# mLSTM in a fused two-layer kernel: the causal mask kept in PSUM by signed row products, and its prologue rearranged

## Chip, cores and metric

The kernel runs as one program on one core of a Trainium2 chip. The metric is the device time of one execution in microseconds (us), as the median over several executions. Where and how long the engines work is read from one profiled execution.

Engines are named as the profile names them: PE (TensorE matmuls), PEld (its weight loads), DVE (VectorE), ACT (ScalarE), POOL (GpSimd), SP (SyncE, which here only issues transfers; SPq and ACTq are the queues of SP and ACT).

## The reference, cut to what matters

Two layers are applied to x of shape (16, 128, 128): attention and a quantised feed-forward block, then an mLSTM and a mixture of experts (MoE), each with a layer norm in front and a residual behind. The change lies in and around the mLSTM. It takes the normalised x as q and the context as k and v, with 8 heads of 16 columns:

```python
ig = x @ igate_kernel + igate_bias          # x is [q, k, v] side by side
fg = x @ fgate_kernel + fgate_bias
# for each of 16 batches and 8 heads, S = 128 positions:
log_fg = jax.nn.log_sigmoid(fg)
cs = jnp.concatenate([jnp.zeros((1, 1), q.dtype), jnp.cumsum(log_fg, axis=0)], axis=0)
fg_mat_full = cs - cs.T
ltr = jnp.tril(jnp.ones((S, S), bool))
log_D = jnp.where(ltr, fg_mat_full[1:, 1:], -jnp.inf) + ig.T
max_log_D = jnp.max(log_D, axis=-1, keepdims=True)
D = jnp.exp(log_D - max_log_D)
C = (q @ (k.T / jnp.sqrt(DH))) * D
normalizer = jnp.maximum(jnp.abs(C.sum(-1, keepdims=True)), jnp.exp(-max_log_D))
out = C / (normalizer + EPS) @ v
```

The exponent log_D - max_log_D is, above the mask, a sum of one number per column (`gain`, ig minus cs) and one per row (`peak`, the running maximum of gain, with a minus sign).

## The kernel before

The program is five blocks of code one after another: preparation, attention, feed-forward (`ffn_phase`), mLSTM (`mlstm_phase`, in two blocks: a prologue and a loop), MoE. All five engines meet at the end of each block. Inside a block each engine runs a list written by hand in a fixed order, and waits on semaphores. `order.then` adds an instruction and waits for it; `order.add` does not wait.

Layouts hold one batch of 128 positions on 128 partitions. A number that needs more than 16 bits is split in parts: fp32 operands of the big products in a high and a low fp16 half, `peak` and `gain` in `NSPLIT` = 3 bf16 parts.

The feed-forward block ends with ACT making the high halves of the expert weights (`moe_hi`) and then of the values: `v2[:, 0]` from `ctx_sb`, 2048 elements per partition. In the middle of that block the step of the second quantisation is found: DVE takes the maximum over `hmax` (L1596), PE spreads it over the partitions (`widest(1)`), DVE goes on in `scales(1)` (L1558). Meanwhile POOL fills `rowW` and `rowX` with ones and builds `spread` by three `affine_select` (L1501), and SP issues 24 transfers that stack the context's halves in `kS`: `stack_part` issues one transfer per head, of 16 partitions.

The mLSTM prologue first makes the gate weights' halves `gk2` on DVE, turns the biases (`gb_turned`), finishes the layer norm, and PE transposes the normalised x (`qT2`, halves made by ACT and DVE). The halves of q are stacked in `qS` by 24 transfers from three queues (SP 12, POOL 8, ACT 4). PE forms the gates, DVE scales them into `gates` (four instructions, L1851), PE transposes both kinds (L1905). Then a chain follows on DVE and ACT: log-sigmoid by Exp and Ln, a scan to `csum`, `gain`, a scan to `peak`, `guard`, and the three parts of `peak`; POOL makes the three parts of `gain`. SP and ACT send each part to one row of `rowX` and `rowW`.

The loop runs over the batches b = 0..15, with two groups g of four heads (a 128x512 tile each). Per batch:

- PE `exponents(b)`: for each g a mask product (`identb` times `future`, 512 columns) that opens one of `RING` = 3 banks `psA`, then eight products with 6 rows of `rowW` and `rowX`;
- PE `scores(b)`: eight products of 48 rows into `psS` (3 banks); PE `values(b - 2)`: 24 products into `psN`;
- ACT `decays(b)`: Exp of both psA tiles; `high(b, g)`: the fp16 high half of `cmat`; `sums(b - 2)`: psN to `num`;
- DVE `weigh(b, g)`: scores times decay; `squares(b - 3)`, `mean_squares(b - 4)`; behind batches 3, 6, 9 and 12 one `low_weights` for the MoE;
- POOL: the low half of `cmat`, for each g.

## Time and profile before

| what | value |
|---|---|
| median of 3 runs | 517.16 us (517.08 to 519.4) |
| the profiled execution, its device time | 516.8 us |
| its span in the trace | 515.0 us |
| PE busy, share of the span | 415.2 us, 81% |
| DVE busy | 395.2 us, 77% |
| ACT busy | 360.1 us, 70% |
| POOL busy | 285.5 us, 55% |
| feed-forward block, in the span | 293 to 334 us |
| mLSTM prologue | 334.4 to 357 us |
| mLSTM loop and tail | 357 to 419 us |

A block's time is set by whichever engine comes last to its end. Inside a block, the idle time of an engine says nothing by itself: it must be asked what ended it. The starts below are microseconds from the start of the span.

### The profile page before, as it was taken

The numbers are of one execution on the slowest core, as the hardware profiler recorded it, in microseconds if no ns is written. First come the engines' busy times: TensorE is split into PE (matmuls) and PEld (weight loads), VectorE is DVE, ScalarE is ACT, GpSimd is POOL, SyncE is SP. The second block draws the span as 40 slices with busy tenths as digits, with TensorE's granted clock in tenths as the row PEclk, the third lists the DMA queues.
The fourth block names the chain that finished last, engine by engine and source line by source line (L and its number), as shares of the span: only waits on it lengthen the run. The fifth ranks groups of instructions, "written<-read, shape, count | busy, mean of one in ns | idle before, by whom it ended". The sixth has DMA issues, their size and how long they took to land. (4 is left out here: it accounts for less than half of the span.)

```text
span 515.0 us, 14922 instructions
## 1 busy us (share of the span) xinstructions
PE 415.2 (81%) x5703; PEld 316.8 (62%) x5715; DVE 395.2 (77%) x942; ACT 360.1 (70%) x676; POOL 285.5 (55%) x327
## 2 busy tenths in 40 slices
PE   6337887999999999999998574462999318999996
PEld 5226777888888888888886421250555214566664
DVE  7986586898888888898988598863677787666665
ACT  4586595989899898989884477743888435655553
POOL 3542686757677767767452145035898430667562
PEclk9767998999999999999999955755555557999999
DMA  8400700000000000000000061014000000000000
GB/s 201 134 1 1 181 2 3 1 3 3 3 0 0 2 3 1 0 0 3 4 3 1 3 99 26 0 30 110 3 3 2 2 0 1 0 3 22 22 17 26
DMA packets 19251, 11.83 MB, mean 23 GB/s; under 512 B 10064, under 2 KB 17128, under 8 KB 19192
## 3 DMA queue, kind: packets, MB, share of 16 engines
q1 hardware_dynamic: 18220, 10.07, 8.6%
q0 software_dynamic: 384, 0.60, 0.6%
q8 instruction: 38, 0.62, 0.5%
q10 hardware_dynamic: 588, 0.36, 0.3%
q14 instruction: 21, 0.17, 0.1%
HBM read 6.64 MB, written 1.05 MB: 15 GB/s over the span
## 5 line engine op out<-in xcount | busy, mean ns | idle before, releaser
L852 POOL TENSOR_TENSOR gprob<-gprob 128x512 f16<-128x512 f32 x64 | 76.4, 1210 | 56.2 <-ACT gprob L1148 56.1
L2194 POOL TENSOR_TENSOR inter<-inter 128x512 f16<-128x512 f32 x30 | 34.7, 1157 | 23.7 <-ACT inter L2246 23.7
L1148 ACT CAST gprob<-gprob 128x512 f16<-128x512 f32 x64 | 38.0, 617 | 14.0 <-DVE gprob L1235 14.0
L1235 DVE SCALAR_TENSOR_TENSOR gprob<-psG,prob 128x512 f32<-128x512 f32 x64 | 41.1, 683 | 6.2 <-issue 3.8
L1227 DVE TENSOR_REDUCE negmax<-aux 128x4 bf16<-128x512 f32 x64 | 41.6, 683 | 2.3 <-PE aux L960 1.7
L1932 POOL TENSOR_TENSOR cmat<-cmat 128x512 f16<-128x512 f32 x32 | 39.7, 1265 | 4.8 <-ACT cmat L2006 4.8
L2239 ACT ACTIVATE act_g<-psEG 128x512 f32<-128x512 f32 x32 | 19.1, 597 | 30.7 <-PE psEU L2361 30.2
L2324 DVE TENSOR_TENSOR prod<-act_g,psEU 128x512 f32<-128x512 f32 x32 | 22.0, 687 | 23.1 <-ACT act_g L2239 22.9
L1129 ACT ACTIVATE qT<-aux,biasT 128x128 f32<-128x128 f32 x124 | 35.4, 373 | 4.9 <-PE aux L937 4.9
L1172 ACT ACTIVATE prob<-psS 128x512 f32<-128x512 f32 x64 | 34.9, 602 | 4.6 <-PE psS L978 4.5
L1005 PE MATMUL psV<-vx,gprob 128*128 128x65 f16 x768 | 34.3, 195 | 4.5 <-issue 2.0
L970 PE MATMUL psS<-qT,kT 64*128 64x128 f32 x512 | 36.3, 281 | 0.0
L1005 PEld LDWEIGHTS psV<-vx,gprob 128*128 128x128 f16 x768 | 29.6, 98 | 10.3 <-issue 5.5
L2032 DVE SCALAR_TENSOR_TENSOR cmat<-psMS,decay 128x512 f32<-128x512 f32 x32 | 20.6, 685 | 18.0 <-ACT decay L2001 17.9
L1018 PE MATMUL aux<-woT,attT 128*128 128x128 f32 x256 | 32.7, 280 | 1.0 <-ACT attT L1142 1.0
L970 PEld LDWEIGHTS psS<-qT,kT 64*128 64x128 f32 x512 | 31.1, 188 | 1.7
L1018 PEld LDWEIGHTS aux<-woT,attT 128*128 128x128 f32 x256 | 30.0, 192 | 1.3 <-ACT attT L1142 1.3
L1142 ACT COPY attT<-aux 128x512 f32<-128x512 f32 x32 | 18.7, 586 | 16.3 <-PE aux L1013 16.3
L2361 PE MATMUL psEG<-xTe,moe_w 128*128 128x512 f16 x108 | 30.0, 387 | 0.0
L2361 PE MATMUL psEU<-xTe,moe_w 128*128 128x512 f16 x108 | 29.9, 386 | 0.0
L1244 DVE TENSOR_TENSOR att<-psV,rsum 128x256 f32<-128x256 f32 x64 | 27.2, 425 | 3.3
L937 PE MATMUL aux<-xT,wT 128*128 (+1 forms) x372 | 27.0, 225 | 2.7 <-PEq L331 2.7
(367 smaller groups left out, 1186.6 us busy)
## 6 DMA issues: line engine op xcount, KB each, us to landing
kS<-ctxT SPq DMA_DIRECT2D x24, 64.0 KB, 2.3
out_dram<-x_sb SPq DMA_DIRECT2D x4, 256.0 KB, 2.4
qS<-qT SPq DMA_DIRECT2D x12, 64.0 KB, 2.9
raw<-in_L_xattn_Wq_dram SPq DMA_DIRECT2D x1, 512.0 KB, 10.2
raw<-in_L_xattn_Wk_dram SPq DMA_DIRECT2D x1, 512.0 KB, 6.9
raw<-in_L_xattn_Wv_dram SPq DMA_DIRECT2D x1, 512.0 KB, 6.9
raw<-in_L_xattn_Wo_dram SPq DMA_DIRECT2D x1, 512.0 KB, 6.5
w<-in_L_ffn_w_dram SPq DMA_DIRECT2D x2, 256.0 KB, 3.0
```

Source lines behind the costliest of these rows:

```text
L852: nc.gpsimd.tensor_tensor(side(gprob2[:, pair, 1], z), side(gprob[:, pair], z), side(gprob2[:, pair, 0], z), ALU.subtract).then_inc(gplo_r ...
L970: mm_(psS[odd][:, j], kT[rows_of(h), par, h // 2], qT[rows_of(h), par, h // 2], start=(j == 0), stop=False, skip_group_check=True)
L1005: mm = mm_(v[:, j * (DK + 1):(j + 1) * (DK + 1)], gprob2[:, u // 2, p_part, HG * (u % 2) + j], vx2[:, par, v_part, h], start=(j == 0 and p ...
L1018: mm = mm_(into, attT[:, c], woT[:, c], start=(c == 0), stop=(c == CH - 1))
L1129: ins = nc.scalar.activation(qT[:, par, c], frm[:, j], ACT.Identity, bias=biasT[:, c:c + 1])
L1148: nc.scalar.copy(side(gprob2[:, pair, 0], z), side(gprob[:, pair], z)).then_inc(gphi_ready, 1)
L1172: nc.scalar.activation(prob[:, u // 2, HG * (u % 2):HG * (u % 2) + HG], psS[u % 2][:], ACT.Exp, scale=DK ** -0.5 / W_UP ** 2).then_inc(pro ...
L1227: v.tensor_reduce(negmax[:, u], psM[u // 2][u % 2][:], AX.X, ALU.max, negate=True).then_inc(negmax_ready, 1)
L1235: v.scalar_tensor_tensor(out=side(gprob[:, pair], z), in0=psG[z][:], scalar=1e-6 * G_UP, in1=side(prob[:, pair], z), op0=ALU.max, op1=ALU. ...
L1932: nc.gpsimd.tensor_tensor(cmat2[:, b % 3, 1, g], cmat[:, b % 2, g], cmat2[:, b % 3, 0, g], ALU.subtract).then_inc(clo_ready, 1)
L2194: nc.gpsimd.tensor_tensor(inter2[:, ring, 1], inter[:, ring], inter2[:, ring, 0], ALU.subtract).then_inc(lo_ready, 1)
L2361: mm = mm_(banks[bank][:], w2[:, kind, w_part, e], xT2[:, x_part, TG * t:TG * t + TG], start=(w_part + x_part == 0), stop=(w_part == 1))
```

## The change

Six edits in one:

1. **Mask kept in PSUM.** `psA` is now one bank per group g, held over the whole loop. A mask product opens it only for b = 0 and b = 8 (for b = 0 already in the prologue). For the other batches `exponents(b)` adds 12 rows: the 6 of batch b and 6 with the opposite sign that take away batch b - 1. It therefore waits until both `decays` of batch b - 1 have read. The signed parts `less_peak3` (DVE) and `less_gain3` (POOL) are made at the prologue's end, and SP sends them by six transfers at the loop's start; PE waits for them ahead of `exponents(1)`.
2. **Values.** Both halves of `v2` are made by POOL at the end of the attention block: two memsets, a cast and a subtraction. ACT's cast, POOL's memsets in the prologue and its subtraction in the loop go.
3. **Gate weights.** `gk2` and `gb_turned` are made by DVE in the feed-forward block, between the maximum and `scales(1)`.
4. **Gates' chain.** The forget gates come first and are transposed alone. One table set serves Exp and Ln. The scan to `csum` takes `low` and `soft` directly.
5. **Parts.** Each part of `peak` and `gain` is sent as soon as it stands; the third part is one subtraction that rounds to bf16; `guard` comes after the parts of `peak`.
6. **Stacks.** `stack_part` issues one transfer for two heads (32 partitions). `kS` and `qS` have a fourth place, the low halves again, so the scores use 64 rows. `rowW` and `rowX` grow from 4096 to 4608 elements. `psS` has 4 banks.

```diff
-STACK = 3 * HW1
+STACK = 4 * HW1
...
+            order.add(nc.gpsimd.memset(v2[:, 0, :, :, HW1:], 1.0))
+            order.add(nc.gpsimd.memset(v2[:, 1, :, :, HW1:], 0.0))
+            order.then(nc.gpsimd.tensor_copy(v2[:, 0, :, :, 0:HW1], by_head))
+            order.add(nc.gpsimd.tensor_tensor(v2[:, 1, :, :, 0:HW1], by_head, v2[:, 0, :, :, 0:HW1], ALU.subtract))
...
     for c in chunks:
-        for a in range(2):
-            row = HW1 * (2 * c + a)
-            at = 64 * a + HW1 * place
-            eng.dma_start(dest[at:at + HW1, c], halves[row:row + HW1, part]).then_inc(sem, 16)
+        eng.dma_start(dest[place:P:4, c], halves[2 * HW1 * c:2 * HW1 * c + 2 * HW1, part]).then_inc(sem, 16)
...
-            nc.scalar.copy(ahead["v2"][:, 0, :, :, 0:HW1], ctx_sb[:].rearrange("p b (h e) -> p b h e", h=H1))
...
             v.tensor_reduce(top[:, 1:2], hmax[:], AX.X, ALU.max).then_inc(top_ready, 1)
+            dve.wait_ge(later["gate_in"], 16 * 4)
+            flat_gk, gk2 = later["gk"][:].rearrange("p s k h -> p s (k h)"), later["gk2"]
+            order.then(v.tensor_scalar(gk2[:, 0], flat_gk, W_UP, None, ALU.mult))
+            order.add(v.scalar_tensor_tensor(out=gk2[:, 1], in0=flat_gk, scalar=W_UP, in1=gk2[:, 0], op0=ALU.mult,
+                                             op1=ALU.subtract))
+            order.add(v.tensor_copy(later["gb_turned"][:].rearrange("p k (r j) -> p k r j", r=2),
+                                    later["gb"][:].rearrange("p k (j r) -> p k r j", r=2)))
             scales(1)
...
-            nc.scalar.preload_act_table(ACT.Exp)
+            nc.scalar.preload_act_table_set(EXP_LN)
...
-            nc.scalar.preload_act_table(ACT.Exp)
+            act.wait_ge(ahead["rows_set"], 2)
+            for part in range(NSPLIT):
+                act.wait_ge(gain_parts, part + 1)
+                act.dma_start(rows_of(rowW, NSPLIT + part, 0), gain3[:, part]).then_inc(gain_in, 16)
             act.wait_ge(guard_psum, 1)
...
-            order.then(v.tensor_tensor(low[:], low[:], soft[:], ALU.subtract))
-            order.then(v.tensor_tensor_scan(csum[:], ones[:], low[:], 0.0, ALU.mult, ALU.add))
-            v.tensor_tensor(gain[:], psF[:, 0], csum[:], ALU.subtract).then_inc(gain_ready, 1)
+            order.then(v.tensor_tensor_scan(csum[:], low[:], soft[:], 0.0, ALU.add, ALU.subtract))
+            dve.wait_ge(gatesT_psum, 2)
+            v.tensor_tensor(gain[:], psF[0][:, 0], csum[:], ALU.subtract).then_inc(gain_ready, 1)
...
+        @block.sync
+        def _(sp):
+            for part in range(NSPLIT):
+                sp.dma_start(rows_of(rowX, 2 * NSPLIT + part, 1), less_peak3[:, part]).then_inc(old_in, 16)
+                sp.dma_start(rows_of(rowW, 3 * NSPLIT + part, 1), less_gain3[:, part]).then_inc(old_in, 16)
...
-                for g in range(G):
-                    n = G * b + g
-                    after(pe, d_ready, n - RING + 1)
-                    mm_(psA[n % RING][:], identb[:], future[:].unsqueeze(1).to_broadcast([P, GH, P]), start=True,
-                        stop=False, skip_group_check=True)
+                s, c = divmod(b, HALF)
+                fresh = c == 0
+                after(pe, d_ready, G * b)
+                if fresh and b:
+                    for g in range(G):
+                        mask(pe, g)
                 if b == 0:
                     pe.wait_ge(peak_in, 16 * NSPLIT)
                     pe.wait_ge(gain_in, 16 * NSPLIT)
+                if b == 1:
+                    pe.wait_ge(old_in, 16 * 2 * NSPLIT)
```

The order of instructions at three places follows; a count behind a row means as many alike in a row.

DVE in the feed-forward block, before, from the maxima of the hidden values (`hmax`) through `scales(1)`:

```order
L1594 TENSOR_REDUCE hmax<-hid 128x1 x16
L1596 TENSOR_REDUCE top<-hmax 128x1
L1558 TENSOR_REDUCE topall<-psFR 128x1
L1559 TENSOR_SCALAR step<-topall 128x1
L1561 RECIPROCAL inv<-step 128x1
```

The same place of the change:

```order
L1599 TENSOR_REDUCE hmax<-hid 128x1 x16
L1601 TENSOR_REDUCE top<-hmax 128x1
L1604 TENSOR_SCALAR gk<-gk 128x48
L1605 SCALAR_TENSOR_TENSOR gk<-gk 128x48
L1607 COPY gb_turned<-gb 128x16
L1563 TENSOR_REDUCE topall<-psFR 128x1
L1564 TENSOR_SCALAR step<-topall 128x1
L1566 RECIPROCAL inv<-step 128x1
```

The three gate instructions now stand between the maximum and `topall`.

SP from the stack of q's halves to the end of the mLSTM, before:

```order
L1428 DMA qS<-qT 16x2048 x12
L1779 DMA rowX<-peak 4x32x128 x3
L1757 UNCONDITIONAL_BRANCH
L2172 UNCONDITIONAL_BRANCH
L2176 DMA out_dram<-x_sb 128x4x128 x4
```

The same place of the change (L1771 ends the prologue, L1936 starts the loop's block):

```order
L1434 DMA qS<-qT 32x2048 x8
L1796 DMA rowX<-peak 4x32x128 x3
L1771 UNCONDITIONAL_BRANCH
L1936 UNCONDITIONAL_BRANCH
L1939 DMA rowX<-less_peak 4x32x128
L1940 DMA rowW<-less_gain 4x32x128
L1939 DMA rowX<-less_peak 4x32x128
L1940 DMA rowW<-less_gain 4x32x128
L1939 DMA rowX<-less_peak 4x32x128
L1940 DMA rowW<-less_gain 4x32x128
```

Eight transfers stand where twelve stood, and six new ones stand behind the block's boundary.

PE from the gates' transposes (`psMF`) through batches 0 and 1, before:

```order
L1905 MATMUL psMF<-ident,gates 128x128 x2
L1908 MATMUL psME<-ident,guard 128x128
L1757 UNCONDITIONAL_BRANCH
L1939 UNCONDITIONAL_BRANCH
L1948 MATMUL psMA<-future,identb 128x512 x2
L1956 MATMUL psMA<-rowX,rowW 128x128 x8
L1968 MATMUL psMS<-qS,kS 128x128 x8
L1948 MATMUL psMA<-future,identb 128x512 x2
L1956 MATMUL psMA<-rowX,rowW 128x128 x8
L1968 MATMUL psMS<-qS,kS 128x128 x8
```

The same place of the change:

```order
L1916 MATMUL psMF<-ident,gates 128x128 x2
L1768 MATMUL psMA<-future,identb 128x512 x2
L1922 MATMUL psME<-ident,guard 128x128
L1771 UNCONDITIONAL_BRANCH
L1954 UNCONDITIONAL_BRANCH
L1975 MATMUL psMA<-rowX,rowW 128x128 x8
L1986 MATMUL psMS<-qS,kS 128x128 x8
L1975 MATMUL psMA<-rowX,rowW 128x128 x8
L1986 MATMUL psMS<-qS,kS 128x128 x8
```

The first mask products stand in the prologue, and the loop's second batch has none.

## Rows read from the trace of the kernel before

**Rows 1.** One microsecond by engine; behind POOL's share the granted clock (PEclk).

```profile
432.00:433.00 1.00, 1.00 (x6) 0.44 (x5) 0.93 (x3) 0.99 (x3) 0.00 (x0) 0.88 0.00 0
```

**Rows 2.** Timeline of the loop: start, duration, engine, line, operation, count.

```profile
395.95 1.08 ACT L2001 ACTIVATE decay<-psMA 128x512 f32<-128x512 f32 x2
397.25 0.61 PE L1956 MATMUL psMA<-rowX,rowW 6*128 6x128 bf16 x8
398.00 2.27 POOL L1932 TENSOR_TENSOR cmat<-cmat 128x512 f16<-128x512 f32 x2 [0.36 <-ACT cmat L2006]
398.33 0.81 PE L1978 MATMUL psMN<-v,cmat 128*128 128x17 f16 x24
398.60 1.08 ACT L2001 ACTIVATE decay<-psMA 128x512 f32<-128x512 f32 x2
```

**Rows 3.** Timeline of the attention block's end.

```profile
283.29 2.27 POOL L852 TENSOR_TENSOR gprob<-gprob 128x512 f16<-128x512 f32 x2 [2.73 <-ACT gprob L1148]
292.50 0.27 DVE L1265 TENSOR_REDUCE rowmax<-x_sb 128x1 f32<-128x128 f32 x1
```

**Rows 4.** POOL's groups by shape: count, then busy us and mean ns of one.

```profile
L882 POOL TENSOR_SCALAR turns<-arg 128x512 f32<-128x512 f32 x14 | 8.6, 618 | 1.3
L1926 POOL TENSOR_TENSOR v<-ctx_sb,v 128x2048 f16<-128x2048 f32 x1 | 3.9, 3909 | 3.6 <-SPq L1910 3.6
L1492 POOL MEMSET rowW<- 128x4096 bf16 x1 | 3.5, 3511 | 17.6 <-DVE xq L1586 17.6
```

**Rows 5.** Timeline of the feed-forward block around the second step.

```profile
313.09 3.77 POOL L1501 TENSOR_SCALAR_AFFINE_SELECT spread<-spread 128x1024 bf16<-128x1024 bf16 x3
314.85 0.17 DVE L1596 TENSOR_REDUCE top<-hmax 128x1 f32<-128x16 f32 x1
315.90 0.29 DVE L1558 TENSOR_REDUCE topall<-psFR 128x1 f32<-128x128 f32 x1 [0.89 <-PE psFR L1646]
```

**Rows 6.** Timeline from the feed-forward block into the mLSTM prologue.

```profile
331.97 0.84 DVE L1620 BATCH_NORM_STATS2 bnst<-x_sb 128x6 f32<-128x128 f32 x4
332.31 1.89 ACT L1549 CAST v<-ctx_sb 128x2048 f16<-128x2048 f32 x1
334.49 0.20 DVE L1833 TENSOR_SCALAR gk<-gk 128x48 f16<-128x48 f32 x1 [1.67 <-PEq L1476]
334.85 0.99 DVE L1836 COPY gb_turned<-gb 128x16 f32<-128x16 f32 x1
334.87 0.94 POOL L1787 MEMSET v<- 128x128 f16 x1
```

**Rows 7.** Timeline of the prologue, from the gates to the peak.

```profile
346.09 0.67 DVE L1851 SCALAR_TENSOR_TENSOR gates<-psMI,gb_turned 128x64 f32<-128x64 f32 x4 [1.54 <-PE psMI L1881]
346.81 0.69 PE L1905 MATMUL psMF<-ident,gates 128*128 128x128 f32 x2 [0.76 <-DVE gates L1851]
348.51 1.28 ACT L1817 ACT_TABLE_LOAD   x1
350.15 0.29 DVE L1860 TENSOR_TENSOR low<-low,soft 128x128 f32<-128x128 f32 x1 [2.00 <-ACT soft L1817]
351.26 0.42 DVE L1864 TENSOR_TENSOR_SCAN peak<-zeros,gain 128x128 f32<-128x128 f32 x1
```

**Rows 8.** Timeline from the parts of the peak into the loop.

```profile
353.60 2.57 ACTq L1825 DMA_DIRECT2D rowW<-gain  x3
353.94 1.87 SPq L1779 DMA_DIRECT2D rowX<-peak  x3
357.27 1.01 PE L1948 MATMUL psMA<-future,identb 128*128 128x512 bf16 x2 [4.73 <-PEq L1757]
359.17 0.61 PE L1956 MATMUL psMA<-rowX,rowW 6*128 6x128 bf16 x8 [0.89 <-DMA rowW<-gain]
362.28 1.08 ACT L2001 ACTIVATE decay<-psMA 128x512 f32<-128x512 f32 x2
```

**Rows 9.** One low half of the expert weights beside POOL.

```profile
377.56 2.19 DVE L2049 SCALAR_TENSOR_TENSOR moe_w<-moe_w 128x1152 f16<-128x1152 f32 x1
```

More of the change, by code:

```diff
@@ L216, in attention_phases @@
     with ExitStack() as loop:
[L217 removed]
+        attention_loop(nc, T, sb, loop, x_sb, ctx_sb, ctxT2, identb, ident, bnst, mv, later, steps, places, **buf)
 def prepare_phase(nc, T, sb, scope, x_sb, ctx_sb, ctxT2, ident, identb, bnst, mv, rstd, steps,
@@ L1484, in _ @@
                              .to_broadcast([P, H1])).then_inc(w_in, 16)
-            for place, part in enumerate((0, 0, 1)):
+            for place, part in enumerate((0, 0, 1, 1)):
                 stack_part(sp, ahead["kS"], ctxT2, place, part, ahead["kS_in"])
@@ L1746, in mlstm_phase, with rows_of, mask @@
     qS_in, qS_lo_in = sem("ml_qS_in"), sem("ml_qS_lo_in")
-    peak_in, gain_in = sem("ml_peak_in"), sem("ml_gain_in")
-    def place(b):
-        return HALF * (b % 2) + b // 2
-    def rows_of(a, row):
-        return a[row:row + 97:32].rearrange("k j b q -> k (j b) q")
+    peak_in, gain_in, old_in = sem("ml_peak_in"), sem("ml_gain_in"), sem("ml_old_in")
+    psA = [scope.enter_context(nc.psum_tensor(f"psMA{i}", [P, GH, P], F32)) for i in range(G)]
+    def rows_of(a, row, first):
+        return a[row:row + 97:32, first:first + HALF].rearrange("k c j q -> k (c j) q")
+    def mask(pe, g):
+        nc.tensor.matmul(psA[g][:], identb[:], future[:].unsqueeze(1).to_broadcast([P, GH, P]), start=True,
+                         stop=False, skip_group_check=True)
     with ExitStack() as prep, nc.Block() as block:
@@ L1817, in _ @@
             nc.scalar.activation(soft[:], soft[:], ACT.Ln, bias=1.0).then_inc(soft_ready, 1)
-            nc.scalar.preload_act_table(ACT.Exp)
+            act.wait_ge(ahead["rows_set"], 2)
+            for part in range(NSPLIT):
+                act.wait_ge(gain_parts, part + 1)
+                act.dma_start(rows_of(rowW, NSPLIT + part, 0), gain3[:, part]).then_inc(gain_in, 16)
             act.wait_ge(guard_psum, 1)
-            nc.scalar.activation(eguard[:].rearrange("p s r j c -> p (s r j c)"), psE[:], ACT.Exp,
+            nc.scalar.activation(eguard[:].rearrange("p r b j -> p (r b j)"), psE[:], ACT.Exp,
                                  scale=-1.0).then_inc(eg_ready, 1)
-            act.wait_ge(ahead["rows_set"], 2)
-            act.wait_ge(gain_parts, 1)
-            for part in range(NSPLIT):
-                act.dma_start(rows_of(rowW, NSPLIT + part), gain3[:, part]).then_inc(gain_in, 16)
         @block.vector
@@ L1841, in _ @@
             order.add(v.memset(zeros[:], 0.0))
-            order.add(v.memset(ones[:], 1.0))
             for t in range(4):
@@ L1848, in _ @@
             dve.wait_ge(gate_psum, 1)
[L1849 to L1853 removed]
+            for k in (1, 0):
+                for r in range(2):
+                    v.scalar_tensor_tensor(out=gates[:, k, r], in0=psI[:, :, k, r], scalar=1.0 / W_UP,
+                                           in1=gb_turned[:, k, GH1 * r:GH1 * r + GH1].unsqueeze(1)
+                                           .to_broadcast([P, B, GH1]),
@@ L1863, in _ @@
+            v.tensor_tensor(gain[:], psF[0][:, 0], csum[:], ALU.subtract).then_inc(gain_ready, 1)
             dve.wait_ge(gain_ready, 1)
             order.then(v.tensor_tensor_scan(peak[:], zeros[:], gain[:], MASKED, ALU.add, ALU.max))
-            v.tensor_tensor(guard[:], csum[:], peak[:], ALU.add).then_inc(guard_ready, 1)
-            dve.wait_ge(guard_ready, 1)
-            for part in range(NSPLIT):
-                v.tensor_copy(peak3[:, part], peak[:]).then_inc(parts_ready, 1)
-                dve.wait_ge(parts_ready, part + 1)
-                if part < NSPLIT - 1:
-                    order.then(v.tensor_tensor(peak[:], peak[:], peak3[:, part], ALU.subtract))
+            v.tensor_copy(peak3[:, 0], peak[:]).then_inc(parts_ready, 1)
@@ L1910, in mlstm_phase @@
     with ExitStack() as loop, nc.Block() as block:
-        psA = [loop.enter_context(nc.psum_tensor(f"psMA{i}", [P, GH, P], F32)) for i in range(RING)]
         psS = [loop.enter_context(nc.psum_tensor(f"psMS{i}", [P, GH, P], F32)) for i in range(RING)]
@@ L2000, in decays @@
                     after(act, c_ready, n - G + 1)
-                    nc.scalar.activation(decay[:, g], psA[n % RING][:], ACT.Exp).then_inc(d_ready, 1)
+                    nc.scalar.activation(decay[:, g], psA[g][:], ACT.Exp).then_inc(d_ready, 1)
             def high(b, g):
@@ L2071, in _ @@
                                               op0=ALU.mult, op1=ALU.max))
-            for odd in range(2):
-                fs = factor[:, odd::2].rearrange("p c (j r) -> p c j r", r=2)
-                order.add(v.tensor_tensor(fs, fs, eguard[:, odd].rearrange("p r j c -> p c j r"), ALU.max))
-            order.sync()
+            fs = factor[:].rearrange("p b (j r) -> p b j r", r=2)
+            order.then(v.tensor_tensor(fs, fs, eguard[:].rearrange("p r b j -> p b j r"), ALU.max))
             order.then(v.tensor_scalar(factor[:], factor[:], 1e-6, 1e18, ALU.add, ALU.min))
```

112 lines of the change are left out of this document (57 added, 55 removed).

## The prediction, made before the changed kernel was run

> **What bounds the kernel now.** I read the windows by stage first, then the timeline of each stage that the change touches, asking of each wait what ended it.
>
> The loop has ACT in front. Its two decays start at 395.95 and again at 398.60, so a batch takes 2.65 us [rows 2]. In that time ACT works 1.08 us on decays, then on two casts and a sum. PE's exponents start at 397.25 and its values at 398.33, so exponents with scores take 1.08, and the values 0.81 [rows 2]. With two masks of 1.01 us [rows 8] PE fills its time too, but works ahead of ACT through three psA banks: exponents that started at 397.25 were ready well before the decays of 398.60. POOL is busy 2.27 of each 2.65 [rows 2]. So taking masks off PE gives the loop nothing; it must only not harm it.
>
> The blocks' boundaries and the prologue are chains in which one engine after another waits, and there each operation taken out counts in full. The MoE behind them is PE-bound, and its clock is granted at full 2.4 GHz only from about 432.2 on; before that it is the lower level, 1.2 GHz [rows 1].
>
> **Part by part**, as shifts of the end.
>
> *Attention's end, +0.2.* POOL is done at 285.56, DVE at 292.77 [rows 3]. POOL gets two memsets, a cast and a subtraction. The same subtraction took 3.91 [rows 4]. A memset took at most 0.94 [rows 6]; two back to back I take at 1.3. The cast has no row; by POOL's one-input operation at 0.62 for 512 elements it is at most 2.5 for 2048 [rows 4], and as a part of the 0.62 is fixed I take 2.1. The sum with handovers is 7.4, so POOL ends at 293.0, 0.2 behind DVE. Bounds: 0, and +2.5 if the cast takes as long as the subtraction.
>
> *Gate weights in the feed-forward block, +0.9.* DVE ends the maximum at 315.02 and starts `topall` at 315.90, when PE has delivered [rows 5]. In those 0.88 us the three instructions fit if nothing holds them: the first two take 0.36 from start to start, the third some 0.2 [rows 6]. But the copy of 16 elements took 0.99 and ended at 335.84, just as POOL's memset of 335.81 ended [rows 6]; and a DVE instruction with two SBUF inputs took 2.19 beside POOL [rows 9]. At 315.0 POOL is in its three `affine_select`, 1.26 each [rows 5], and they come 0.9 later than before, as each row memset grows by an eighth of 3.51 [rows 4]: from about 313.97 to 317.74. If one of them is waited for once, the cost is 0.56 + 1.26 - 0.88 = 0.94, which I take as 0.9. Bounds: 0, and +2.1 if the copy comes behind the last of them (317.95 instead of 315.90).
>
> By the Trainium skill, "SBUF — State Buffer", section "SBUF: two separate sides", DVE and GpSimd share a port pair as an exclusive lock, which a one-input DVE operation in a two-port mode takes against any GpSimd work and a two-input one only against GpSimd work that reads SBUF. The copy and the 2.19 us agree. By that rule each of the three instructions can be held here, and the cost would lie at the upper bound, not at mine.
>
> *Boundary to the mLSTM, -1.4.* DVE is done at 332.81, ACT at 334.20 because of the cast of 1.89 [rows 6], and the new block's first row starts at 334.49. Without the cast ACT is done at 332.4, DVE is last, and the block starts 1.39 earlier.
>
> *Gate weights out of the prologue, -1.4.* From 334.49 to 335.84 DVE does nothing else [rows 6]; the layer norm then starts at once. PE's products with the context start at once too and are done just as the first transposes are due, so I count no loss there. The `ones` memset is too short to count.
>
> *Forget gates first, -0.5.* Two of four gate instructions (0.67 [rows 7]) and one of two transposes (0.69 together, each over 0.35) leave the chain: 0.33 and some 0.2.
>
> *Tables, -1.3.* The load ahead of Ln took 1.28, with the handover behind it [rows 7]. The one behind Ln was hidden.
>
> *Subtraction, -0.3.* 0.29 and its handover [rows 7].
>
> *Parts and the new transfers, +0.3.* Let Q be the end of the peak's scan, 351.68 before [rows 7]. Before, SP issued from Q+2.26, 0.62 each, the last at Q+3.5 [rows 8]; exponents(0) ran at Q+7.49, 4.0 behind that, and decays(1) at Q+10.6 [rows 8]. Now the parts stand at about Q+0.4, Q+1.25 and Q+1.7, so exponents(0) come at Q+5.7, 1.8 earlier. But exponents(1) wait for six more transfers, which SP issues only behind the boundary. ACT sends its last part of the gain by about Q+2.4 and then makes `eguard`, to Q+3; the loop's block started 1.1 behind ACT's last issue (356.17 to 357.27 [rows 8]), other boundaries take 0.3, so I take 0.7: Q+3.7. Five issues of 0.62 later the sixth starts, Q+6.8. Landing: 4.0 at most, as before, and two thirds of it, 2.6, if the queue is free of q's stack; I take 3.4. Then exponents(1) run at Q+10.2 and decays(1) at Q+10.9, 0.3 later than before. Everything that the early parts won is lost in this wait. Bounds: -1.0 and +1.2. Behind that wait stand PE's whole list and through it ACT's decays.
>
> The stack of q moves a third more bytes in two thirds of the issues. It is due only by exponents(0), and up to some 2 us of lateness there is covered by the same wait.
>
> *Loop, 0.* exponents(b) now start behind decays(b - 1): 0.61 plus handovers of 0.1. ACT needs 2.65 - 1.08 = 1.57 until its next decays, so 0.86 is left over. PE's list without masks is 1.9 of 2.65. At b = 8 masks of 1.01 come between: 1.01 + 0.61 + 0.1 = 1.72 against 1.57, +0.15 once. One instruction fewer behind the loop gives that back. The cover is ACT's casts; without it each batch costs up to 0.7 more.
>
> *Clock in the MoE, +0.2.* Everything arrives earlier, the rise need not. Each microsecond by which it comes later within the MoE costs about half of one. Bounds: -0.4 and +1.6.
>
> Sum: 0.2 + 0.9 - 1.4 - 1.4 - 0.5 - 1.3 - 0.3 + 0.3 + 0.2 = -3.3. Against the profiled execution's 516.8 (515.0 of span and 1.8 around it) this is 513.5. The median of the runs, 517.16, stands 0.36 above it, so as a median I forecast 513.8.
>
> **Rivals.**
>
> *Bigger gain.* The six transfers land before exponents(1) are due, and POOL holds DVE nowhere. Then decays(1) come at Q+5.7+0.61+2.5 = Q+8.8, 2.1 earlier than in my sum, and the 0.9 goes: 510.8 to 511.7. For it: a free queue. Against it: six issues of 0.62 from a boundary that cannot come before Q+3 already end at Q+6.7, and exponents(1) would be due at Q+7.4.
>
> *Collisions.* POOL is late at attention's end and DVE is held to the upper bound in the feed-forward block: +2.3 and +1.2 over my terms, or one of them with a late clock: 515.5 to 517.3, no change. For it: the 0.99 us copy.
>
> *The early parts do not help.* q's stack, now heavier, still fills the queues when the parts are issued, and their transfers with the six behind them land 1.5 to 2 late: 515.3 to 515.8. For it: exponents(0) had to wait 4.0 behind the last issue before.
>
> *Slower: the single bank puts PE and ACT in series.* values(b - 2) stand ahead of exponents(b + 1) on PE and wait for POOL, which is busy 2.27 of 2.65. If POOL's low half comes so late that PE is not free when the decays end, exponents start late and ACT waits. It decides from about 1.3 us of lateness per batch, 0.86 of it cover; to end above 519.7 it must cost 5.9 over 14 batches, 0.42 each. Against it: POOL's low half is ready 4.3 behind the start of its batch's decays (395.95 to 400.27 [rows 2]), and the values that need it come due behind the next decays, exponents and scores, at 2.65 + 1.08 + 1.08 + 0.1 = 4.9. For it: that slack is only 0.6, on an engine that DVE can hold, as above.
>
> **How the numbers follow.** My own case, 512.0 to 515.3: 0.48. Bigger gain 0.17, collisions 0.15, late parts 0.12, series 0.08. The likeliest time is 513.8. To leave out no more than 2 in 10 the range goes from 511.2, inside the bigger gain, to 516.8, inside the collisions. A measurement here tells about 0.5% from no change, 2.6 us: faster means below 514.57. That takes most of my case (0.42), the bigger gain (0.17) and a little of the rest (0.03): 0.62. Slower is the series case with little besides, 0.07, and the rest, 0.31, is the same.
>
> **What the new profile would show.** Right: POOL's subtraction ends near 293.0; `topall` 1.7 to 2.0 behind the end of the maximum instead of 0.9; the mLSTM's first DVE row is a layer norm row, straight behind the last statistics; no table load between Exp and Ln; exponents(0) some 1.8 earlier behind the peak, and PE then idle 2 to 3 us ahead of exponents(1), ended by a transfer; decays every 2.65 us. Wrong: PE idle in the loop ahead of exponents with ACT waiting for psA; DVE instructions of 16 elements that take over 1 us; a clock that rises more than 12 us into the MoE.

## The result, and the profile after

| | before | changed |
|---|---|---|
| median of the first comparison | 518.26 us (4 runs) | 511.81 us (510.9 to 513.51, 4 runs) |
| the profiled execution: time, span | 516.8, 515.0 us | 510.9, 509.2 us |
| from attention's end to the end of the span | 222.23 us | 218.58 us |

The first comparison's ratio (changed over before) is 0.988, with a 95% interval of 0.984 to 0.992. Two more comparisons of the same code (below) gave 0.994 (0.992 to 0.996) with 8 and with 12 runs: 514.17 beside 517.1, and 513.8 beside 516.86, so 2.9 and 3.1 us. The kernel before, too, stood higher in the first comparison (518.26, two of its four runs at 519.4) than in the later ones. The forecast was 513.8.

I read the two traces from milestone to milestone, because the changed kernel's first trace is ahead of the old one before any changed line has run. Attention's end (the end of the last `rowmax`):

```profile
284.15 2.10 POOL L928 CAST v<-ctx_sb 128x2048 f16<-128x2048 f32 x1
286.34 3.92 POOL L929 TENSOR_TENSOR v<-ctx_sb,v 128x2048 f16<-128x2048 f32 x1
...
290.35 0.27 DVE L1274 TENSOR_REDUCE rowmax<-x_sb 128x1 f32<-128x128 f32 x1
```

DVE ends at 290.62, 2.15 earlier than in [rows 3]. POOL ends at 290.26, 0.36 before DVE, so the values' halves cost nothing here. The feed-forward block around the second step:

```profile
311.81 3.78 POOL L1507 TENSOR_SCALAR_AFFINE_SELECT spread<-spread 128x1024 bf16<-128x1024 bf16 x3
312.70 0.17 DVE L1601 TENSOR_REDUCE top<-hmax 128x1 f32<-128x16 f32 x1
312.79 0.22 DVE L1604 TENSOR_SCALAR gk<-gk 128x48 f16<-128x48 f32 x1
313.05 0.21 DVE L1605 SCALAR_TENSOR_TENSOR gk<-gk 128x48 f16<-128x48 f32 x1
313.18 1.13 DVE L1607 COPY gb_turned<-gb 128x16 f32<-128x16 f32 x1
314.21 0.28 DVE L1563 TENSOR_REDUCE topall<-psFR 128x1 f32<-128x128 f32 x1
```

From `top` to `topall` it is 1.51 where [rows 5] have 1.05. The two instructions on the weights pass; the copy ends at 314.31, with the second select (311.81 + 2 x 1.26 = 314.33). Then the boundary and the gates' chain:

```profile
330.27 0.84 DVE L1632 BATCH_NORM_STATS2 bnst<-x_sb 128x6 f32<-128x128 f32 x4
331.43 0.38 DVE L1391 BATCH_NORM_AGGREGATE mv<-bnst 128x2 f32<-128x6 f32 x4 [0.32 <-PEq L1482]
331.84 0.17 DVE L1398 TENSOR_SCALAR rstd<-mv 128x16 f32<-128x16 f32 x1
...
341.63 0.62 DVE L1861 SCALAR_TENSOR_TENSOR gates<-psMI,gb_turned 128x64 f32<-128x64 f32 x4 [1.54 <-PE psMI L1893]
...
343.88 0.42 DVE L1870 TENSOR_TENSOR_SCAN csum<-low,soft 128x128 f32<-128x128 f32 x1 [0.72 <-ACT soft L1836]
...
344.67 0.42 DVE L1874 TENSOR_TENSOR_SCAN peak<-zeros,gain 128x128 f32<-128x128 f32 x1
```

The mLSTM starts 0.32 behind the last statistics instead of 1.68, straight with the layer norm, and from `gates` to the peak's scan it is 3.04 instead of 5.17 [rows 6, 7]: no table load, one transpose, no subtraction. From the peak into the loop:

```profile
339.38 8.08 SPq L1434 DMA_DIRECT2D qS<-qT  x8
...
340.54 0.59 SPq L1434 DMA_DIRECT2D qS<-qT  x1
...
344.05 1.69 SPq L1434 DMA_DIRECT2D qS<-qT  x1
...
347.56 1.88 SPq L1796 DMA_DIRECT2D rowX<-peak  x3
350.18 0.53 SPq L1939 DMA_DIRECT2D rowX<-less_peak  x1
...
352.80 0.61 PE L1975 MATMUL psMA<-rowX,rowW 6*128 6x128 bf16 x8 [5.37 <-DMA rowX<-peak]
353.06 0.53 SPq L1940 DMA_DIRECT2D rowW<-less_gain  x1
...
353.42 1.08 ACT L2019 ACTIVATE decay<-psMA 128x512 f32<-128x512 f32 x2 [5.39 <-PE psMA L1975]
...
355.71 0.61 PE L1975 MATMUL psMA<-rowX,rowW 12*128 12x128 bf16 x8 [1.76 <-DMA rowW<-less_gain]
356.32 1.09 ACT L2019 ACTIVATE decay<-psMA 128x512 f32<-128x512 f32 x2 [0.33 <-PE psMA L1975]
```

The columns are start, duration, engine and line, as before. Here the forecast went wrong. The first part of the peak stood at about 345.4, but SP issued it at 347.56: its eight transfers of q's stack had taken 8.08 us to issue. The row of eight hides that they are uneven, so two of them stand alone above: the early ones took 0.47 to 0.66 each, the last three 1.47, 1.69 and 1.68, though all move 128 KB. The windows of two microseconds show what was different (last three numbers: clock, busy share of the transfer engines, GB/s):

```profile
341.00:343.00 2.00, 1.55 (x27) 1.04 (x23) 1.03 (x6) 0.00 (x0) 1.99 (x5) 0.50 0.90 273
...
345.00:347.00 2.00, 0.05 (x1) 0.05 (x1) 1.86 (x7) 0.00 (x0) 1.68 (x5) 0.50 0.96 270
347.00:349.00 2.00, 0.43 (x1) 0.13 (x1) 0.38 (x1) 0.28 (x1) 0.27 (x1) 0.50 0.82 244
349.00:351.00 2.00, 0.00 (x0) 0.00 (x0) 0.00 (x0) 0.00 (x0) 0.00 (x0) 0.50 0.30 63
```

From 341 until about 349 the transfer engines are nearly full with q's stack (from 339 to 341 their share is 0.26). Behind it the row transfers go by at a share of 0.3, and from 349 to 351 no compute engine does anything. Last, the middle of the loop, where the mask is made anew for b = 8, and the MoE's clock:

```profile
371.63 2.20 DVE L2067 SCALAR_TENSOR_TENSOR moe_w<-moe_w 128x1152 f16<-128x1152 f32 x1
...
372.04 1.09 ACT L2019 ACTIVATE decay<-psMA 128x512 f32<-128x512 f32 x2
...
373.19 1.04 PE L1768 MATMUL psMA<-future,identb 128*128 128x512 bf16 x2 [0.73 <-ACT decay L2019]
...
375.75 1.09 ACT L2019 ACTIVATE decay<-psMA 128x512 f32<-128x512 f32 x2
```

The step to the decays of b = 8 takes 3.71, but not because of the masks: the kernel before takes 3.70 at the same place (377.97 to 381.67), where DVE has a low half of the expert weights in hand (2.20 here, 2.19 in [rows 9]) and ACT waits for `cmat` behind it. So the new masks fell into a step that was long anyway.

```profile
426.00:427.00 1.00, 1.00 (x5) 0.37 (x4) 0.93 (x3) 0.99 (x3) 0.00 (x0) 0.67 0.00 0
```

A granted clock of 0.67 over this microsecond, between the levels 0.5 and 1, puts the rise at 426.7; it was at 432.2 in [rows 1]. That is 5.6 earlier for a MoE that starts 6.06 earlier (first transpose 416.15 for 422.21), so the rise moved with the work to within half a microsecond. It doesn't always: in the ten traces of the table below it comes 9.6 to 12.2 behind that transpose, and the time from decays(15) to the end goes with it, from 113.62 to 114.59.

### The profile page after: what moved, and what is told of

Read it like the earlier page. It is cut to its first block and busy times, and to the rows that moved or that the text cites. A ratio compares the mean times of both kernels' runs of the same rounds, so it can differ in the third digit from the quotient of the medians.

```text
span 509.2 us, 14852 instructions
## 1 busy us (share of the span) xinstructions
PE 402.8 (79%) x5675; PEld 314.1 (62%) x5687; DVE 395.1 (78%) x939; ACT 356.0 (70%) x673; POOL 288.8 (57%) x326
## 3 DMA queue, kind: packets, MB, share of 16 engines
HBM read 6.64 MB, written 1.05 MB: 15 GB/s over the span
```

## The experiments

All start from the changed kernel. Times of single traces are compared from attention's end on, by the distances in the table at the end of this section.

**The same code again** (no edit), and later once more on the chip of the best version.

> The changed kernel once more. Theory A (the 2.15 us by which its profile was ahead already at the end of the attention block are chance, from where TensorE's clock rose at that block's start): the last row maximum of the attention block ends anywhere between 290.6 and 292.8 in this profile, and from there to the mLSTM's second pair of decays the distance stays 65.7 us, within 0.3. Theory B (the change itself speeds the part ahead of it, through other addresses in SBUF): the row maximum ends at 290.6 again. Time about 0.7 to 1.2% under the kernel before, in either.

> The changed kernel again, on the same chip as the next. The first comparison gave a ratio of 0.988, the repeat 0.994. If the changed code is worth the 3.6 that the two traces show outside of attention, the ratio is 0.991 to 0.995; if it is worth all of the first difference, 0.987 to 0.989.

Measured: 514.17 (8 runs; 0.994) and 513.8 (12 runs; 0.994, 0.992 to 0.996). Attention ended at 291.27 and 292.37; from there to the end it took 219.03 and 219.33, where the first trace had 218.58. So the changed code is worth 2.9 to 3.7, and the rest of the first difference comes from ahead of it and from the runs of the kernel before. What differs there is the granted clock (behind POOL's share) early in attention. Windows of 50 to 54 us, of before, of the first changed trace and of the last repeat:

```profile
50.00:54.00 4.00, 3.59 (x40) 3.62 (x41) 0.77 (x2) 1.14 (x4) 2.56 (x7) 0.58 0.53 139
```

```profile
50.00:54.00 4.00, 3.70 (x68) 3.41 (x65) 1.90 (x4) 2.29 (x8) 3.25 (x9) 1.00 0.73 181
```

```profile
50.00:54.00 4.00, 3.99 (x47) 4.00 (x48) 0.69 (x1) 1.53 (x6) 2.83 (x8) 0.63 0.61 153
```

The first of these ends attention at 292.77, the second at 290.62, the third at 292.37. All fourteen traces agree: the three with 1.00 here end it at 290.6 to 291.3, the eleven with 0.57 to 0.64 at 292.3 to 296.6. What decides the dip stays open.

**The mask not kept.** One mask product per batch again, three banks, no signed rows; all else of the change stays.

```diff
-    RING = 4
+    RING = 3
...
-                sp.dma_start(rows_of(rowX, 2 * NSPLIT + part, 1), less_peak3[:, part]).then_inc(old_in, 16)
-                sp.dma_start(rows_of(rowW, 3 * NSPLIT + part, 1), less_gain3[:, part]).then_inc(old_in, 16)
...
-                if fresh and b:
+                if b:
                     for g in range(G):
-                        mask(pe, g)
+                        after(pe, d_ready, G * b + g - RING + 1)
+                        mask(pe, (G * b + g) % RING)
```

> The changed kernel with a mask product for each batch and group and three psA banks, as before, and without the rows of opposite sign and their six transfers; all else as changed. My theory (keeping the mask in PSUM gains nothing in the loop and costs the wait for the six transfers): decays(1) start 2.5 us behind decays(0) instead of 2.9, the 14 steps behind them take 39.0 us as before, and the end comes 0.4 us earlier than in the changed kernel, too little for the times to tell. Rival (fewer columns on TensorE is what pays): the steps get longer without it and the end comes over 1 us later.

Measured: 513.85 (0.993, 0.991 to 0.996), the same as with signed rows. The loop from decays(1) to decays(15) takes 38.97 with its masks and 38.96 to 39.00 without. In the trace decays(1) come 2.48 behind decays(0), where the changed kernel has 2.90, 3.22 and 3.46. So the title's edit gains nothing in the loop and costs 0.4 to 1.0 at its head; the medians are too coarse to show this (513.85 for 514.17). The whole distance from attention's end is 218.61, under both repeats but not under the first trace, as the clock in the MoE rose later here (11.2 behind its first transpose).

**The six new transfers from two queues.** SP issues the three of the peak, ACT those of the gain.

```diff
-                sp.dma_start(rows_of(rowW, 3 * NSPLIT + part, 1), less_gain3[:, part]).then_inc(old_in, 16)
...
+            for part in range(NSPLIT):
+                act.dma_start(rows_of(rowW, 3 * NSPLIT + part, 1), less_gain3[:, part]).then_inc(old_in, 16)
```

> The changed kernel with the six transfers of opposite sign shared: SP sends the three of the peak, ACT the three of the gain, ahead of its first decays. If exponents(1) wait for SP's issuing (0.53 to 0.58 each, six in a row), the last one is issued 1.7 us earlier, the wait goes, and decays(1) start 2.5 us behind decays(0): 0.4 us gained. If they wait for the transfers' own way (2.7 us from the last issue), the same times: no gain beyond what the issue gives. If ACT's issuing delays decays(0), the gain is lost.

Measured: 513.5 (0.993, 0.990 to 0.995), decays(1) 3.02 behind decays(0). The trace is of the slowest of the seven runs (519.4), whose attention ended at 296.64.

```profile
357.26 1.73 SPq L1939 DMA_DIRECT2D rowX<-less_peak  x3
357.27 2.09 ACTq L2030 DMA_DIRECT2D rowW<-less_gain  x3
...
363.32 0.61 PE L1974 MATMUL psMA<-rowX,rowW 12*128 12x128 bf16 x8 [1.86 <-DMA rowW<-less_gain]
```

All six are issued by 359.36, and exponents(1) still wait until 363.32. Counted from the first of the six issues that is 6.06, where the changed kernel's three traces have 5.53, 5.68 and 5.94. The issues are not the limit.

**Halved transfers, on one queue and on two.** Both kernels leave out the other half of the subtraction, so their results are wrong for group 1 from batch 1 on; they serve for this wait alone.

```diff
-                sp.dma_start(rows_of(rowX, 2 * NSPLIT + part, 1), less_peak3[:, part]).then_inc(old_in, 16)
+                sp.dma_start(rows_of(rowX, 2 * NSPLIT + part, 1)[0:2], less_peak3[0:P // 2, part]).then_inc(old_in, 16)
```

> The changed kernel with only the first half of each of the six signed-row transfers (64 of 128 pieces; the other half of the subtraction is left out, so group 1 is wrong from batch 1 on). If exponents(1) wait for a stream that takes its time by bytes or pieces: the six take 1.8 us less and decays(1) come 2.5 behind decays(0), like the kernel before. If each transfer costs a fixed time whatever its size: 2.9 to 3.2 as in the changed kernel.

> The changed kernel with the six signed-row transfers both halved (as old_half, group 1 loses its subtraction) and issued from two queues (as split_old). Halving alone and splitting alone left decays(1) 3.0 to 3.2 behind decays(0). If both the issues (six at 0.57 on one queue) and the transfers' own stream (some 0.6 each of 32 KB) end at the same time, so that taking away one leaves the other, both together give 2.5. If it is a latency that neither changes: 3.0 to 3.2.

Measured: one run each, 513.13 and 515.25. Decays(1) come 3.21 and 3.01 behind decays(0), both where the changed kernel has it (2.90 to 3.46); exponents(1) start 6.14 and 6.11 behind the first of the six issues. The first with one queue, the second with two:

```profile
354.79 0.51 SPq L1940 DMA_DIRECT2D rowW<-less_gain  x1
...
358.16 0.61 PE L1975 MATMUL psMA<-rowX,rowW 12*128 12x128 bf16 x8 [2.06 <-DMA rowW<-less_gain]
```

```profile
353.66 1.77 SPq L1939 DMA_DIRECT2D rowX<-less_peak  x3
...
359.77 0.61 PE L1974 MATMUL psMA<-rowX,rowW 12*128 12x128 bf16 x8 [1.86 <-DMA rowW<-less_gain]
```

Half the bytes take the same time. So the wait is not for issues, and not for one stream that all bytes share; the theory of two limits that end together falls too. It would be too much to say that bytes don't count, and the windows show why. In the one-queue trace the transfer engines are at a share of 0.15 to 0.17 from 354 to 357, with 18 to 32 GB/s; in the third trace of the changed kernel it is 0.27 to 0.28 over the same microseconds, with 57 to 61 GB/s. A halved transfer fills two rows instead of four, each still from 32 pieces of 256 bytes, and it kept about half as much of the engines busy for as long. That is what one would see if the engines share a transfer out by rows: then halving left the work of each engine that took part as it was. Whether the pieces or bytes of one row set the time is therefore untested; it needs a run with shorter rows, or with the same pieces in more rows.

**q's stack lighter, first way.** The fourth place is zeroed by POOL and 4 of the 16 transfers go.

```diff
-            sp.wait_ge(qlo_ready, 4)
-            stack_part(sp, qS, qT2, 3, 1, qS_in, range(0, GH - 2))
...
+            g.memset(qS[:], 0.0).then_inc(q_zeroed, 1)
```

> The changed kernel with q's stack filled in three of its four places, as before: the fourth place is zero from one memset on POOL while it is idle, so four of 16 transfers of 128 KB go, and the small product of the two low halves is left out, as it was before the change. Theory (the peak's parts are late because SP's queue and the transfer engines are full of q's stack: SP's eight issues took 8.1 us and the row transfers began at 347.56, 2.5 us behind the end of the peak's scan): SP is free 1.5 to 2 us sooner, exponents(0) come 1.3 to 1.8 us earlier against the peak's scan, the boundary too, and about 1.5 us of it reach the end. Rival (the parts' own way of 5.2 us from SP's first issue sets it, or the barrier behind eguard): under 0.5 us.

Measured: 519.44 (1.003, 1.001 to 1.006), slower. The memset itself held the chain:

```profile
334.04 7.01 DVE L1398 TENSOR_SCALAR rstd<-mv 128x16 f32<-128x16 f32 x1
334.10 6.92 POOL L1806 MEMSET qS<- 128x8192 f16 x1
```

Sixteen elements on DVE took 7.01 us beside POOL's memset. The Trainium skill, "SBUF — State Buffer", section "SBUF: two separate sides", has it that the shared port pair goes to one of the two for its whole instruction; this trace agrees. Behind that the experiment still told something: the peak's first part was issued 0.76 behind the scan's start instead of 2.9 to 3.5. Exponents(0), however, came 7.2 behind the scan's end, only 0.5 to 0.9 sooner than in the changed kernel. An earlier issue alone is not yet an earlier landing.

**q's stack lighter, second way.** The zeros come from a tile that POOL has set anyway (`coefT`), by four transfers during the feed-forward block.

```diff
+            nothing = later["coefT"][:].bitcast(F16)
+            for c in range(GH1):
+                sp.dma_start(ahead["qS"][3:P:4, c], nothing[2 * HW1 * c:2 * HW1 * c + 2 * HW1]).then_inc(ahead["qS_zero"], 16)
...
-            stack_part(sp, qS, qT2, 3, 1, qS_in, range(0, GH - 2))
```

> The changed kernel with the fourth place of qS zeroed by four transfers in the feed-forward block, so that q's stack is 12 transfers in the prologue instead of 16 (the product of low halves with low halves is left out, as before the change). If q's stack is what delays the parts (the changed kernel issued the first part of the peak 2.5 behind the end of its scan, and the transfer engines were full until then): the stack drains a quarter sooner, some 2 us; SP issues the first part 1.0 to 2.0 sooner; exponents(0) and decays(0) come 1.0 to 1.8 sooner behind the gates (10.0 to 11.0 instead of 11.8 to 12.2), and the end comes 1.0 to 1.8 sooner. If the wait is a fixed latency of the parts' transfers: decays(0) stay at 11.8 to 12.2 behind the gates and the time stays at 511.5 to 514.

Measured: 512.49 (0.990, 0.987 to 0.993).

```profile
341.66 5.03 SPq L1437 DMA_DIRECT2D qS<-qT  x6
...
347.70 1.88 SPq L1802 DMA_DIRECT2D rowX<-peak  x3
...
353.57 0.61 PE L1980 MATMUL psMA<-rowX,rowW 6*128 6x128 bf16 x8 [3.88 <-DMA rowW<-gain]
...
357.22 0.61 PE L1980 MATMUL psMA<-rowX,rowW 12*128 12x128 bf16 x8 [2.50 <-DMA rowW<-less_gain]
```

Decays(0) come 10.29 behind the gates instead of 11.8 to 12.2, and 7.25 behind the peak's scan instead of 8.75 to 9.20, as the first theory said. But decays(1) are now 3.65 behind decays(0): part of what the lighter stack wins is lost again in the wait for the six signed rows. The two costs stand one behind the other. The theory also said that the end comes 1.0 to 1.8 sooner, and this trace doesn't bear that out: from attention's end it takes 219.05, as long as the changed kernel (218.58 to 219.33). Some 0.5 goes in the feed-forward block (1.75 and 17.87 in the table for 1.50 and 17.63), and some 0.9 behind the loop, where the clock rises 12.2 behind the MoE's first transpose instead of 9.6 to 10.5. The median is lower than in both repeats, though on another chip.

**All together, twice.** The lighter stack, masks per batch, and the copy of the biases on ACT:

```diff
-            order.add(v.tensor_copy(later["gb_turned"][:].rearrange("p k (r j) -> p k r j", r=2),
-                                    later["gb"][:].rearrange("p k (j r) -> p k r j", r=2)))
...
+            nc.scalar.copy(later["gb_turned"][:].rearrange("p k (r j) -> p k r j", r=2),
+                           later["gb"][:].rearrange("p k (j r) -> p k r j", r=2))
```

> As q_zero, and without signed rows (a mask product for every batch, six transfers fewer), and with the turned copy of the gate biases made by ACT. If the six new transfers hold exponents(1) behind q's stack: decays(0) to decays(1) in 2.5 instead of 2.9 to 3.2; with the stack's gain decays(1) 12.5 to 13.5 behind the gates instead of 14.7 to 15.4. If the copy held by POOL is what widened the gap at the second step: the maximum of the block starts 1.1 behind the maximum of its core instead of 1.5. In sum 1.9 to 2.7 under the changed kernel, ratio to the kernel before about 0.988 to 0.990. Rival, the loop needs the masks off PE: batches over 2.65 and no gain.

> The same kernel as best2 beside the changed kernel. From attention's end to the end of the span best2 took 215.6 and the changed kernel 218.6 and 219.0; if that is the whole difference, best3 is 2.9 to 3.4 under the changed kernel of this call and its decays(1) come 12.3 behind the gates; if best2 only had a lucky clock in attention, they differ by less than 1.

Measured: 510.11 (0.986, 0.983 to 0.989) and 510.81 (0.989, 0.987 to 0.992), the second beside 513.8 for the changed kernel on the same chip. In the second trace:

```profile
347.30 2.44 ACTq L1844 DMA_DIRECT2D rowW<-gain  x3
347.46 1.88 SPq L1803 DMA_DIRECT2D rowX<-peak  x3
...
352.59 0.61 PE L1969 MATMUL psMA<-rowX,rowW 6*128 6x128 bf16 x8 [3.13 <-DMA rowW<-gain]
```

Exponents(0) come 5.5 behind the end of the peak's scan (347.12), exponents(1) wait for nothing, and from the scan's start to decays(1) it is 9.0 and 9.2 instead of 11.7 to 12.7. This kernel beats both: 3.0 under the changed one on the same chip, and nearly all of it lies between the peak's scan and decays(1). The copy on ACT adds little. Against the changed kernel it takes 0.45 out of the gap at the second step, but DVE's next two large instructions (`hid`, 128x512) then start deeper inside the selects and take 1.87 where the changed kernel had 1.34 and the kernel before 0.91, and from `topall` to `rstd` it is 0.2 to 0.4 more. Against the lighter stack alone, which had lost 0.5 here, the two stretches are 0.5 to 0.7 shorter, so there it gives back what that version lost:

```profile
316.55 1.87 DVE L1623 TENSOR_SCALAR hid<-hid,inv 128x512 f32<-128x512 f32 x2
```

The same pair in the kernel before:

```profile
316.62 0.91 DVE L1602 TENSOR_SCALAR hid<-hid,inv 128x512 f32<-128x512 f32 x2
```

**The values' halves back** on ACT at the feed-forward block's end and on POOL in the mLSTM.

```diff
+            nc.scalar.copy(later["v2"][:, 0, :, :, 0:HW1], ctx_sb[:].rearrange("p b (h e) -> p b h e", h=H1))
...
+            order.add(g.memset(v2[:, 0, :, :, HW1:], 1.0))
+            order.add(g.memset(v2[:, 1, :, :, HW1:], 0.0))
```

> The changed kernel with edit 2 undone: the values' high half on ACT at the feed-forward block's end, memsets in the prologue, the low half on POOL in the loop. If the boundary to the mLSTM waited for ACT's cast: from the maximum of the second step (topall) to the layer norm's scale (rstd) of the mLSTM 1.4 longer than in the changed kernel. If DVE is last there anyway: under 0.3 longer.

```profile
333.33 0.38 DVE L1384 BATCH_NORM_AGGREGATE mv<-bnst 128x2 f32<-128x6 f32 x4 [1.61 <-PEq L1475]
333.74 0.91 DVE L1391 TENSOR_SCALAR rstd<-mv 128x16 f32<-128x16 f32 x1
```

Measured: one run, 515.04. The boundary's gap is 1.61 again, 1.29 more than without the cast. There is also a cost that I had not foreseen: POOL's memsets now hold `rstd` for 0.91 instead of 0.17, and the gates come 0.73 later. Moving the values is worth 2.0 at these two places. The whole distance is 2.9 longer than the mean of the changed kernel's three; the rest lies in the wait for the parts and behind the loop, where identical code varies as well.

**The gate weights back** in the prologue.

```diff
+            order.then(v.tensor_scalar(gk2[:, 0], flat_gk, W_UP, None, ALU.mult))
+            v.scalar_tensor_tensor(out=gk2[:, 1], in0=flat_gk, scalar=W_UP, in1=gk2[:, 0], op0=ALU.mult,
+                                   op1=ALU.subtract).then_inc(gk_ready, 1)
+            order.then(v.tensor_copy(gb_turned[:].rearrange("p k (r j) -> p k r j", r=2),
```

> The changed kernel with edit 3 undone (gate weights and turned biases made in the prologue). If they cost there what the kernel before shows: from topall to the layer norm's scale 1.4 longer than in the changed kernel, and the maximum to topall 1.05 instead of 1.51: in sum 0.9 longer. If PE's products or transfers in the prologue are last anyway, the gates come at the same distance and nothing is lost.

```profile
332.92 0.20 DVE L1845 TENSOR_SCALAR gk<-gk 128x48 f16<-128x48 f32 x1 [0.32 <-PEq L1482]
...
333.42 0.16 DVE L1848 COPY gb_turned<-gb 128x16 f32<-128x16 f32 x1
333.62 0.38 DVE L1391 BATCH_NORM_AGGREGATE mv<-bnst 128x2 f32<-128x6 f32 x4
```

Measured: one run, 514.7. In the prologue the three take 0.70, not 1.39: with no memset beside it the copy needs 0.16. The gap at the second step is 1.06 instead of 1.5, but the `hid` pair behind it takes 1.75 instead of 1.34. In the kernel before, with the same gap, it took 0.91: there POOL's selects had started 1.76 ahead of `top`, and with the longer row memsets of edit 6 they start 0.9 ahead of it. So far as the table goes, 1.01 - 0.45 = 0.56 is lost, not 0.9.

Edits 4 and 5 were not undone, and of edit 6 only q's stack was made lighter. What is said of the rest is read from the traces before and after the change.

The distances, worked out from the starts in each trace (us):

| kernel | top to topall | topall to rstd | rstd to gates | gates to peak | peak to decays(0) | to decays(1) | to decays(15) | to the end | attention's end to the end |
|---|---|---|---|---|---|---|---|---|---|
| before | 1.05 | 20.39 | 9.80 | 5.17 | 8.53 | 2.49 | 38.96 | 113.76 | 222.23 |
| changed | 1.51 | 17.63 | 9.79 | 3.04 | 8.75 | 2.90 | 39.00 | 113.88 | 218.58 |
| again | 1.50 | 17.63 | 9.79 | 3.04 | 9.15 | 3.22 | 38.96 | 113.66 | 219.03 |
| third time | 1.49 | 17.63 | 9.79 | 3.04 | 9.20 | 3.46 | 38.96 | 113.68 | 219.33 |
| mask per batch | 1.49 | 17.63 | 9.79 | 3.04 | 8.95 | 2.48 | 38.97 | 114.17 | 218.61 |
| lighter stack | 1.75 | 17.87 | 9.79 | 3.04 | 7.25 | 3.65 | 38.97 | 114.59 | 219.05 |
| all together, first | 1.06 | 17.86 | 9.79 | 3.04 | 6.74 | 2.48 | 38.95 | 113.62 | 215.62 |
| all together, second | 1.06 | 18.05 | 9.79 | 3.03 | 6.51 | 2.49 | 38.97 | 113.93 | 216.13 |
| values back | 1.51 | 18.91 | 10.52 | 3.04 | 9.58 | 3.11 | 38.97 | 114.14 | 221.85 |
| gates back | 1.06 | 18.64 | 9.79 | 3.03 | 9.68 | 3.07 | 38.95 | 113.65 | 219.94 |

The stretch from `rowmax` to `top`, 22.08, is left out; it is the same but for up to 0.2.

## Why the prediction was right, and which of its steps were not

The total was right, the chains that it added up mostly too, and one term was not. The first comparison, 511.81, is 2.0 below the forecast; it is the repeats that agree with it. Against the mean of the three traces of the changed kernel:

| term | predicted | measured |
|---|---|---|
| attention's end | +0.2 | 0 |
| gate weights in the feed-forward block | +0.9 | +0.45 |
| boundary, and gate weights out of the prologue | -2.8 | -2.76 |
| forget gates first, tables, subtraction | -2.1 | -2.13 |
| parts and new transfers | +0.3 | +1.21 (0.63, 1.35, 1.64) |
| loop | 0 | 0 |
| behind the loop | +0.2 | 0 |
| sum | -3.3 | -3.25 |

**What was removed from a chain counted in full**: the two rows that hold those terms are within 0.1 (the second, -2.13, by the traces alone). The two halves of the first, -1.4 each, are not what each edit is worth by itself, as the copy of the biases was slow only beside the memsets that edit 2 took away: undone alone, moving the values is worth 2.0, and the gate weights out of the prologue 0.7 there. **The loop** behaved as said: exponents behind the decays fit. That the masks for b = 8 cost nothing, where 0.15 was forecast, was luck of their place, in a step of 3.7 us; the forecast of decays every 2.65 us had missed the two steps of 3.7 that both kernels have.

**The step that failed is "Parts and the new transfers"**, +0.3 with bounds -1.0 and +1.2; measured +1.21, and above the bound in two of three traces. Exponents(0) were to come 5.7 behind the peak's scan and came at 7.7 to 8.2, no sooner than before (7.5). Two sentences of it were wrong. First, that the parts would be issued when they stand: q's stack holds SP until 2.5 to 3.1 behind the scan, with the transfer engines full. With a quarter of the stack gone and no signed rows exponents(0) came at 5.5 and 5.7, my own number. Second, that lateness of the stack is "covered by the same wait": the row transfers land only behind the stack, so its lateness is added to both exponents. Whether SP's late issue or the full engines behind it cost more is not separated: with the peak's first part always issued 0.76 behind the scan's start, exponents(0) came 7.2, 6.2, 5.7 and 5.5 behind its end in the four traces with the lighter stack. The second half of the term erred the other way: exponents(1) were to come 4.5 behind exponents(0), and came 2.9 to 3.5 behind them. The rival "the early parts do not help" had this mechanism at its place. Its 1.5 to 2 on top of my sum was too much; 0.3 to 1.3 came true.

**The gate weights** were caught once, as said, by the copy. The size was off by 0.5: the copy took 1.13, where the sum has 0.2 and then a whole select of 1.26: it ended with the select during which it had started. And `topall` started 0.1 before its end. The list of wrong signs has a DVE instruction of 16 elements of over 1 us; this one is it, and the term of +0.9 itself rests on one, so that sign told nothing. That each of the three can be held, by the rule of the Trainium skill ("SBUF — State Buffer", section "SBUF: two separate sides"), is half borne out: in four traces the first of them took longer too (0.32 twice, 0.47 and 0.56, where it else takes 0.21), but in none are all three held, and none reaches the upper bound of +2.1.

**Attention's end and the clock** were priced at 0.2 each, and cost nothing on the mean; together with the collision these three give back the 0.9 that the parts took. So the sum is right because errors of both signs met, which is luck. "Bigger gain", 510.8 to 511.7, seems at first sight almost to have come true (511.81); it had not: exponents(1) did wait, the copy was held, and 2.15 us came from ahead of attention's end, which the repeats did not give again in full. The clock's step had its price about right: between traces each microsecond by which the rise comes later in the MoE goes with some 0.4 at the end. The slower rival never showed: from decays(1) to decays(15) it takes what it took.

## What to carry to other kernels

The sums over chains came out within 0.1 here, the wait for transfers did not: when a part is sent sooner, look first at what fills the transfer engines at that moment and at how long the issuing queue takes for the transfers ahead of it. An average over a row of issues can hide that the last ones take three times as long as the first. An operation saved on an engine that works ahead (the masks on PE) was worth nothing, while the transfers that paid for it stood on the path. And compare traces from a milestone behind which the code differs: here 2.15 of the first difference of 5.8 between the spans lay ahead of it.

## What the runs showed of the hardware

- Issues of 128 KB transfers on SP took 0.47 to 0.66 us each early in q's stack, and 1.47 to 1.69 at its end, with the transfer engines at a share of 0.9 and more (the first changed trace); issues of 32 KB at a share of 0.3 took 0.53.
- Six transfers of one part each, with 256-byte pieces, held exponents(1) until 5.5 to 6.3 behind the first issue, whether they carried 32 KB in four rows or 16 KB in two, and whether one queue issued them or two; behind the last issue that is 2.1 to 2.9 with one queue and 4.0 with two. The Trainium skill, "Perfetto Trace Analysis", section "DMA Optimizations", advises spreading transfers over issuing engines where making the descriptors is the limit. With issues over by 359.36 and the wait until 363.32 it was not the limit here, and spreading gave nothing.
- A memset of POOL was enough to hold a DVE instruction of 16 elements: 7.01 us beside one of 6.92, 0.91 instead of 0.17 beside small ones. Taking the copy of the biases out of the way moved the collision to the next instructions (`hid`, 1.87 for 1.34).
- Identical code ended attention at 290.6, 291.3 and 292.4, which goes with the granted clock from 50 to 54 (1.00, 1.00 and 0.63).
- The granted clock rose from the lower to the higher level 9.6 to 12.2 behind the start of the MoE's work on PE, though that work is the same in all ten traces of the table.
